# A fused sandwich block on one core: moments and weight sums moved to ScalarE, FFN weights looked up chunk by chunk beside the first FFN chunks, and the last down chunk in two passes

### What does this kernel compute?

```python
# x: (1, 2048, 256); 16 heads of 16; 64 latents; top 4; FFN width 688; lut of 16 values
def _L0_attn_ref(h, Wq, bq, Wv, bv, Wo, bo, latent_keys):      # Wk, bk do not reach the output
    Q = heads(h @ Wq.T + bq);  V = heads(h @ Wv.T + bv)
    latent = latent_keys.reshape(L, H, HD)
    logits = einsum('bhtd,lhd->bhtl', Q, latent) / sqrt(HD)
    top, idx = top_k(logits, 4);  w = softmax(top)
    weighted = einsum('bhtk,bhtkd->bhtd', w, latent rows picked by idx)
    return merge(weighted + V) @ Wo.T + bo

def _L0_ffn_ref(x, lut, gate_idx, up_idx, down_idx):
    gate = x @ lut[gate_idx].T;  up = x @ lut[up_idx].T        # (688, 256) index tables
    return (silu(gate) * up) @ lut[down_idx].T                 # (256, 688) index table

x = x + _layernorm(_L0_attn_ref(_layernorm(x), ...))
x = x + _layernorm(_L0_ffn_ref(_layernorm(x), ...))
```

### What does the change do?

x's moments: only the first group keeps `bn_stats`; for the other seven ScalarE sums x times -1/256 and then squares x minus its mean, group by group, and GpSimd makes the variance and its root. The row sums of `wo` and of the down weights are accumulated by ScalarE. The low parts of `wq`, of the latent blocks and of `wv` go from VectorE to GpSimd. The FFN index columns are laid chunk by chunk, with the down weights in pieces of their own; even gate-and-up pieces lie in bank `GU[1]`, all other pieces in down's bank `Y`. `gate_up(0, f)` waits only for its own piece (odd chunks for piece 4 too), and stands among the later look-ups. The last down chunk has 48 rows: its low weights now stand in rows 64 to 111 beside the high ones in rows 0 to 47, with a second copy of h's high part beside the first, so two passes do what three did. A one-column activation loads ScalarE's table at the start. All five engine lists are reordered. `POOL_PICKS` is empty, so the branches of `by_pool` are not taken, except that the top's shift covers 8 columns in place of 4.

```diff
-PIECES = [(a, min(PW, WALL - a)) for a in range(0, WALL, PW)]
+DOWN = KC * GUW
+PIECES = [(a, PW) for a in range(0, KC * FC * 2 * P, PW)] + [(KC * FC * 2 * P, KC * P)] \
+    + [(a, PW) for a in range(DOWN, WALL, PW)]
 NP = len(PIECES)
-FIRST_DOWN = KC * GUW // PW
+FIRST_DOWN = NC
+LAST_OWN = max(range(0, FIRST_DOWN, 2))
+POOL_PICKS = set()
...
+        def own_bank(i):
+            return i < FIRST_DOWN and i % 2 == 0
         def bank_of(i):
-            return GU[i % 2][:, :, :].rearrange("p u n -> p (u n)")
+            return (GU[1][:, :, :] if own_bank(i) else Y[:, :, :]).rearrange("p u n -> p (u n)")
+        def before_in_bank(i):
+            return max([j for j in range(i) if own_bank(j) == own_bank(i)], default=-1)
...
             def gate_up(g, f):
                 if f == 0:
                     pe.wait_ge(s_rTlo, g + 1)
-                    if g == 0:
-                        pe.wait_ge(s_flo, NP)
+                if g == 0:
+                    pe.wait_ge(s_flo, max(f, LAST_OWN if f % 2 else 0) + 1)
...
             def down(g, f):
                 if f == 0:
                     after(pe, s_y, g)
+                    if g == 0:
+                        pe.wait_ge(s_flo, NP)
                 pe.wait_ge(s_hlo, NC * g + f + 1)
+                at = DOWN + f * D
+                if f < FC:
+                    for t in range(NT):
+                        last = split3(Y[:, t, :], [w[:, f, t * P:(t + 1) * P] for w in (hhi, hlo)],
+                                      [w[:, at:at + D] for w in (fhi, flo)], f == 0 and t == 0, False)
+                else:
+                    if g == 0:
+                        pe.wait_ge(s_pad, 1)
+                    for t in range(NT):
+                        for i, w in enumerate((hhi, hlo)):
+                            last = pe.matmul(Y[:, t, :], w[:, f, t * P:(t + 1) * P], fhi[:, at:at + D],
+                                             start=False, stop=i == 1, skip_group_check=True)
...
             def look_up(i, s):
-                    after(pe, s_flo, i - 1)
+                    after(pe, s_flo, before_in_bank(i) + 1)
...
+            def first_table():
+                act.wait_ge(s_id, 2)
+                act.activation(sq["a"][:, 0, 0:1], ident[:, 0:1], ACT.Copy)
...
             def ffn_weights_lo(i):
                 for f, lo in blocks:
+                    rows, dst = (slice(0, P), flo) if f < FC else (slice(TU, P), fhi)
+                    last = act.activation(dst[rows, a + lo:a + lo + D], bank_of(i)[rows, lo:lo + D], ACT.Identity,
+                                          bias=nm_d[rows, f:f + 1])
...
+            def mean_x(g):
+                act.wait_ge(s_x[load_of(g)], 16)
+                after(act, s_ss["x"], g - 1)
+                for t in range(NT):
+                    at = NT * g + t
+                    last = act.activation(sq["x"][:, t, :], x[:, at, :], ACT.Copy, scale=-1.0 / D,
+                                          accum_out=nm[:, at:at + 1])
+                last.then_inc(s_nm, 1)
+            def squares_x(g):
+                act.wait_ge(s_nm, g)
+                squares("x", lambda t: x[:, NT * g + t, :], g, True)
...
             def h_hi(g, f):
+                if f == FC:
+                    if g == 0:
+                        act.wait_ge(s_pad, 1)
+                    act.activation(hhi[TU:TU + rows, f, :], h32[0:rows, f % 2, :], ACT.Copy)
                 first_part(hhi[0:rows, f, :], h32[0:rows, f % 2, :], s_hhi)
...
+            def centre_down(i):
+                a = PIECES[i][0]
+                act.wait_ge(s_used, STEPS * (i + 1))
+                for f, lo in down_blocks(i):
+                    act.activation(flo[:, a + lo:a + lo + D], bank_of(i)[:, lo:lo + D], ACT.Copy, scale=-1.0 / D,
+                                   accum_out=nm_d[:, f:f + 1]).then_inc(s_cen, 1)
+            def centre_wo():
+                act.wait_ge(s_wo, 16 * 3)
+                for c in range(KC):
+                    act.activation(wlo[:, 2, c, :], w32[:, 2, c, :], ACT.Copy, scale=-1.0 / D,
+                                   accum_out=nm_o[:, c:c + 1]).then_inc(s_ceno, 1)
+                for r in (0, BO_LO):
+                    act.activation(bohi[r:r + 1, :], bo32[r:r + 1, :], ACT.Copy, scale=-1.0 / D,
+                                   accum_out=nm_o[r:r + 1, KC:KC + 1]).then_inc(s_ceno, 1)
...
+            # on GpSimd; before, on VectorE (blocks_lo and wv_lo alike)
+            def wq_lo():
+                pool.wait_ge(s_whi, N_WQ)
+                low(wlo[:, 0, :, :], w32[:, 0, :, :], whi[:, 0, :, :], s_wlo["wq"])
+            def rstds_x0():
+                pool.wait_ge(s_ve["x"], 1)
+                pool.tensor_tensor(rstd["x"][:, 0:NT], ve["x"][:, 0:NT], half[:, 0:NT], ALU.pow).then_inc(s_rs["x"], 1)
...
             # TensorE's list, from the end of piece 5 on
+            look_up(5, 3)
             v(1)
+            gate_up(0, 0)
+            weigh(1)
+            weights_rest(5)
+            gate_up(0, 1)
             look_up(6, 0)
+            attn_rest(1)
             look_up(6, 1)
+            x_rest(3)
             look_up(6, 2)
+            gate_up(0, 2)
             look_up(6, 3)
```

More of the change, by code:

```diff
@@ L126, in build @@
         m8 = [sb(f"m8_{t}", [P, H, 8]) for t in range(NT)]
-        e4 = [sb(f"e4_{t}", [P, H, K_TOP]) for t in range(NT)]
+        e4 = [sb(f"e4_{t}", [P, H, 8]) for t in range(NT)]
         w4 = [sb(f"w4_{t}", [P, H, K_TOP]) for t in range(NT)]
@@ L520, in _ @@
             look_up(6, 2)
-            weights_rest(5)
+            gate_up(0, 2)
             look_up(6, 3)
-            weigh(1)
+            attn_out(1)
+            q(3)
+            weights_rest(6)
+            gate_up(0, 3)
+            q_rest(3)
             look_up(7, 0)
+            gate_up(0, 4)
             look_up(7, 1)
-            weights_rest(6)
-            x_rest(3)
+            logits(3, 0)
             look_up(7, 2)
-            attn_rest(1)
+            logits(3, 1)
             look_up(7, 3)
-            q(3)
@@ L532, in _ @@
-            attn_out(1)
+            turn_probs(2, 0)
+            gate_up(0, 5)
+            turn_residual(1)
+            turn_probs(2, 1)
+            weights_rest(7)
+            turn_x(4)
+            v(2)
             look_up(8, 0)
-            q_rest(3)
+            weigh(2)
             look_up(8, 1)
+            gate_up(1, 0)
             look_up(8, 2)
-            weights_rest(7)
+            attn_rest(2)
             look_up(8, 3)
-            logits(3, 0)
-            logits(3, 1)
+            x_rest(4)
@@ L541, in _ @@
+            gate_up(1, 1)
+            attn_out(2)
             weights_rest(8)
[L542 to L546, removed]
+            q(4)
+            gate_up(1, 2)
+            q_rest(4)
             down(0, 0)
[L548 to L551, removed]
             down(0, 1)
-            gate_up(0, 5)
+            logits(4, 0)
             down(0, 2)
+            logits(4, 1)
@@ L555, in _ @@
             down(0, 3)
[L556 to L564, removed]
-            down(0, 4)
[L566 to L573, removed]
+            turn_probs(3, 0)
@@ L574, in _ @@
+            down(0, 4)
             turn_probs(3, 1)
             turn_x(5)
-            down(1, 0)
[L577 to L583, removed]
+            down(0, 5)
+            turn_residual(2)
+            gate_up(1, 3)
+            gate_up(1, 4)
+            v(3)
+            gate_up(1, 5)
+            weigh(3)
+            down(1, 0)
             gate_up(2, 0)
             attn_rest(3)
-            down(1, 5)
+            down(1, 1)
@@ L600, in _ @@
[L600 to L608, removed]
+            v(4)
+            weigh(4)
+            down(2, 0)
+            gate_up(2, 4)
+            attn_rest(4)
+            down(2, 1)
             q(6)
             attn_out(4)
+            down(2, 2)
+            gate_up(2, 5)
+            down(2, 3)
+            logits(6, 0)
@@ L611, in _ @@
+            down(2, 4)
+            logits(6, 1)
+            turn_probs(5, 0)
+            gate_up(3, 0)
+            turn_probs(5, 1)
+            turn_x(7)
+            turn_residual(4)
+            down(2, 5)
             gate_up(3, 1)
             gate_up(3, 2)
[L613 to L621, removed]
@@ L625, in _ @@
             weigh(5)
+            gate_up(3, 3)
             down(3, 1)
+            gate_up(3, 4)
+            attn_out(5)
+            q(7)
+            down(3, 2)
+            gate_up(3, 5)
             gate_up(4, 0)
-            down(3, 2)
-            q(7)
-            attn_out(5)
             down(3, 3)
+            down(3, 4)
+            logits(7, 0)
             gate_up(4, 1)
-            logits(7, 0)
-            down(3, 4)
             logits(7, 1)
@@ L860, in _ @@
             convert(2)
+            xT_hi(1)
             logits(0, 1)
             wv_hi()
+            xT_lo(1)
             top_exps(0, 0)
+            centre_wo()
+            q_hi(1)
+            mean_x(2)
+            exps(0, 0)
```

(296 more changed lines are left out.)

730 lines of the change are left out of this document (314 added, 416 removed).

### Where does the old version spend its time?

How to read it: one execution, slowest core, us unless ns; L and a number is a source line. 1 busy time by engine, 2 the same in 40 slices (tenths; PEclk the granted TensorE clock), 3 DMA queues, 4 the chain that set the end, 5 groups by cost and what they waited for, 6 DMA issues and landing times.

```text
span 257.9 us, 6246 instructions
## 1 busy us (share of the span) xinstructions
PE 223.5 (87%) x2088; PEld 188.2 (73%) x2088; DVE 213.5 (83%) x1081; ACT 167.3 (65%) x370; POOL 157.3 (61%) x197
## 2 busy tenths in 40 slices
PE   0187674769999988999998999999999999999991
PEld 0144363435564777989887998998999899899991
DVE  5175999998998989999999999999999997246341
ACT  0539884598878777577957677687577567265431
POOL 5330367795610649887696369769938967246351
PEclk9999989599999999999999999999999999999998
DMA  6999999142200000000010100001001001001011
GB/s 165 249 224 276 277 209 224 32 108 56 84 5 3 0 3 1 0 3 5 0 41 4 41 3 0 4 0 44 3 0 43 1 3 41 3 0 44 0 41 41
DMA packets 8099, 14.69 MB, mean 57 GB/s; under 512 B 1282, under 2 KB 7044, under 8 KB 7044
## 3 DMA queue, kind: packets, MB, share of 16 engines
q1 hardware_dynamic: 8068, 14.30, 22.5%
HBM read 12.20 MB, written 2.10 MB: 55 GB/s over the span
## 4 chain that ended last, share of the span: by engine, by line
PE 61%; DVE 18%; ACT 8%; issue 5%; POOL 4%; DMA 2%; SPq 1%; POOLq 0%; DVEq 0%; ACTq 0%
PE GU L298 7%; PE GU L300 6%; PE GU L299 6%; PE GU L445 5%; DVE m L1183 5%; PE Y L298 4%; DVE marked L1193 4%; PE LP L356 4%; PE Y L299 3%; PE Y L300 3%; PE LP L365 3%; PE X L298 3%; PE X L300 3%; PE X L299 3%; DMA idx<-idx_in 2%
## 5 line engine op out<-in xcount | busy, mean ns | idle before, releaser
L298 PE MATMUL GU<-rThi,fhi 128*128 128x256 f32 x176 | 50.7, 288 | 0.8 <-ACT flo L710 0.7
L1193 DVE MATCH_REPLACE8 marked<-m,lg 128x64 f32<-128x64 f32 x256 | 50.4, 207 | 0.0
L299 PE MATMUL GU<-rTlo,fhi 128*128 128x256 f32 x176 | 49.5, 281 | 0.0
L300 PE MATMUL GU<-rThi,flo 128*128 128x256 f32 x176 | 49.4, 281 | 0.0
L1727 POOL TENSOR_TENSOR hlo<-gates,hhi 128x256 fp32r<-128x256 f32 (+1 forms) x48 | 36.3, 759 | 17.3 <-ACT hhi L700 17.0
L1720 POOL TENSOR_TENSOR pr<-pr,r 128x1024 f32<-128x1024 f32 x16 | 32.6, 2039 | 9.5 <-ACT pr L745 7.3
L1183 DVE MAX8 m<-lg 128x8 f32<-128x68 f32 x256 | 37.7, 214 | 0.5 <-ACT lg L740 0.4
L298 PEld LDWEIGHTS GU<-rThi,fhi 128*128 128x128 f32 x176 | 33.1, 188 | 2.0 <-issue 1.6
L1232 DVE TENSOR_SCALAR hot<-rep 128x2048 bf16<-128x2048 bf16 (+1 forms) x36 | 26.0, 730 | 9.9 <-ACT rep L812 9.9
L299 PEld LDWEIGHTS GU<-rTlo,fhi 128*128 128x128 f32 x176 | 33.1, 188 | 0.1
L300 PEld LDWEIGHTS GU<-rThi,flo 128*128 128x128 f32 x176 | 33.1, 188 | 0.0
(11 more groups left out here) (131 smaller groups left out, 628.7 us busy)
## 6 DMA issues: line engine op xcount, KB each, us to landing
idx<-idx_in SPq DMA_DIRECT2D x32, 256.0 KB, 10.7
out<-idx SPq DMA_DIRECT2D x8, 256.0 KB, 2.1
x<-x_in SPq DMA_DIRECT2D x1, 1024.0 KB, 17.7
x<-x_in SPq DMA_DIRECT2D x2, 256.0 KB, 4.8
x<-x_in SPq DMA_DIRECT2D x1, 512.0 KB, 13.3
idx<-idx_in SPq DMA_DIRECT2D x4, 128.0 KB, 3.2
pT<-wq_in SPq DMA_DIRECT2D x1, 256.0 KB, 6.2
pT<-lb_in SPq DMA_DIRECT2D x1, 256.0 KB, 6.2
```

Source lines behind the costliest of these rows:

```text
L298: pe.matmul(out, lh, rh, start=first, stop=False, skip_group_check=True)
L299: pe.matmul(out, lh, rl, start=False, stop=False, skip_group_check=True)
L300: return pe.matmul(out, ll, rh, start=False, stop=last, skip_group_check=True)
L1193: last = dve.match_replace(marked[t][:, h, :], m8[t][:, h, :], lg[t][:, h, 0:L], MARK)
```

### How long did it take before?

| | |
|---|---|
| median of 3 runs | 260.11 us (260.0 to 260.18) |
| the profiled execution | 259.64 us, span 257.9 us |
| PE (TensorE matmuls) busy | 223.5 us (87%) |
| DVE (VectorE) busy | 213.5 us (83%) |
| ACT (ScalarE) busy | 167.3 us (65%) |
| POOL (GpSimd) busy | 157.3 us (61%) |
| chain of waits that ended last | PE 61%, DVE 18%, ACT 8%, issue 5%, POOL 4% |

### What did the forecast say?

The prediction took TensorE to bound the kernel from about 60 us on, with holes before; gains of 4.5 (matmuls), 1.3 (table load) and 6.5 us (holes) summed to 12.3 us, giving 248 us, range 240 to 256.

### Did it help?

Run time went down by 1.8%.

The changed kernel takes 255.43 us (median of 4 runs, 255.06 to 255.55), the kernel before 260.06 us beside it: a ratio of 0.9821, 95% interval 0.9804 to 0.9838. It is faster by 4.6 us and inside the forecast range, but the forecast of 248 us was a gain of 12.1 us.

A forecast was written before the change was run, and what follows sets the result against it.

The forecast's parts named there:

- matmuls removed from the last down chunk: Last down chunk: one matmul of three goes for two tiles and eight groups, 16 x 0.282 = 4.5 us of TensorE.
- earlier table load: Start of the kernel: loading ScalarE's table early takes up to 1.3 us off the start.
- holes in TensorE's work from 20 to 60 us: TensorE idles 12.9 us from 20 to 60 us; unqueued moments and first gate-and-up chunks together were counted at 6.5 us.
- The wait for the normalised x: TensorE's wait for x, 11.6 us with one of 9.2 us, claimed to be most of the 12.9 us of holes.
- its risk: ScalarE, busy 17.73 and 12.62 us from 20 to 60 us, gets some 18 us more, much of it before 60 us.
- The step that failed: From 20 to 60 us: moments no longer queued behind the marks should close about half of 12.9 us of holes.
- Gate-and-up chunks: First chunks between look-ups were to fill some of the remaining holes, a part of the 6.5 us.
- The other side: ScalarE overfull from 20 to 70 us starves VectorE and TensorE some 8 us more: 262 us; chance of slower 0.07.

### Why was the prediction wrong in its size?

The direction and the range held: 255.4 us against 248 forecast, with 240 to 256. The gain did not: 4.6 us of 12.1. The forecast gain was a sum of 4.5 us for the matmuls removed from the last down chunk, 1.3 us for the earlier table load and 6.5 us for holes in TensorE's work from 20 to 60 us. The first and the last of these terms failed; they measured 1.1 us and about 2.8 us.

The main cause of the measured gain is that VectorE has less to do before 60 us. With x's moments alone put back on it (at a place where their input has landed), the kernel lost 2.0 us (ratio 0.9899 where the whole change has 0.9821); with the low parts of three weights and the row sums of `wo` alone put back, it lost 0.8 us (0.9853). VectorE is as busy from 20 to 60 us as before, but it gets sooner to what others wait for: the first gate-and-up matmul of the FFN starts at 74.37 us in the kernel after, at 76.02 us with the moments put back, and at 76.18 us with the low parts and sums put back. The last down chunk in two passes gave 1.1 us (0.9862 with three). Together that is 3.9 of 4.6 us, if the parts add up; no run undid them together. The other 0.7 us is within the intervals and stays open. Three things were never put back: the earlier first moments and table load, with which TensorE is busy for 9.24 us of the first 20 us instead of 7.54; the row sums of the down weights, now on ScalarE; and the layout of the look-up pieces and most of the new order of the lists.

**The two passes were priced four times too high.** The prediction took 16 matmuls at their mean duration of 0.282 us, 4.5 us. Undoing this part alone cost 1.1 us. In the timeline such matmuls last 0.28 us and start 0.12 us apart, so 16 of them are 1.9 us of a dense TensorE, less what the added copy of h costs at the end. TensorE's busy time hides such a change: it was 223.5 us with 2088 matmuls before and 224.0 us with 2072 after. The Trainium skill, "Perfetto Trace Analysis", section "Identifying the Most-Contended Engine", says that TensorE's matmul busy share is no good measure of how close a kernel is to its bound, since matmuls are pipelined. These traces agree, with 16 matmuls fewer and 0.5 us more of busy time. "TensorE: Matmul & The Clock Gate" of the Trainium skill, section "Back-to-back issue gap", gives 262 cycles at 2.4 GHz as the isolated gap of a matmul of 256 columns, by my estimate 0.109 us. The timeline's 0.12 us, at a granted clock of 1.00, lies about a tenth above it.

**The wait for the normalised x was put in the wrong place.** The prediction read 11.6 us of waits over the whole span, one of 9.2 us, as most of the 12.9 us of holes between 20 and 60 us. The waits cut by stretch show that the 9.2 us is the first transposition at the start of the kernel, and that 2.4 us lies between 20 and 60 us. The wait at the start came down to 7.1 us. From 20 to 60 us the longest waits no longer end in GpSimd's x but in ScalarE: 4.5 us until it has read the transposed probabilities out of PSUM, 3.4 us for q's low part.

**The holes closed by 2.8 us, not by 6.5.** Moments were to stop queueing behind VectorE's other work (the marks of the top-4 search), and they did. But ScalarE, at 30.4 of 40 us in that stretch, took the sums and squares and went to 38.4. The prediction had named this as its risk and counted half of the holes for it. ScalarE was not the only limit either: with the moments left out altogether, no engine doing them, ScalarE fell back to 30.8 us and the kernel gained only 1.1 us more by the ratios (1.6 us in three of four executions). VectorE was then busy for 39.3 of 40 us, and what TensorE no longer waited for ScalarE (6.4 us instead of 10.3) it waited for VectorE (4.0 us instead of none). So two engines were full one behind the other, and taking work from one paid only until the other stopped it. The step that failed is the one that let half of the holes close once the moments had left VectorE.

**Gate-and-up chunks could not fill those holes.** The prediction counted on them for a part of the 6.5 us. The first one needs the residual of group 0 and starts at 74.37 us in the kernel after (93.88 us before). The holes lay before 60 us. Where the chunks do stand they are needed: moving eight of them behind the look-ups, with the rest of the order kept, cost 9.3 us, which I had put at under 1 us.

**The hand-written early table load was worth nothing by itself.** The 1.3 us of the load did leave the place where it stood, at 9.38 us, behind the indices and ahead of the first conversion: the first one-hot tile starts at 11.55 us instead of 12.71. But without the hand-written activation the load runs at 0.71 us all the same, since the order of ScalarE's list had changed, and the time differs by 0.2 us, within the intervals. How much of the quicker start lasts to the end was not measured, so the term of 1.3 us is neither confirmed nor refuted.

**The other side** (262 us, a starved TensorE) did not come. ScalarE was overfull as that rival said, and between 20 and 60 us TensorE's waits for it grew from 7.4 to 10.3 us, but its waits for VectorE and GpSimd, 5.5 us there before, were gone.

### What carries over to other kernels?

Price a removed matmul by the distance between starts in a dense stretch, not by its mean duration, and cut a wait by stretch before you assign it to a hole. Judge how far TensorE has come by when a given matmul starts, not by its busy time: with the low parts put back, TensorE was as busy from 20 to 60 us (29.93 us against 29.91) and yet 1.8 us late at the first FFN chunk. When work moves off a full engine, look at the engine that gets it and at the one that is next in the queue, in the same stretch: the gain ends where the second of them fills up. Undo each part alone; a part put back at its old place in a list that has become quicker may meet a wait that the changed kernel does not have, as the moments, put back at their old place, met a load that landed at 36.9 us.

### What did the runs show of the hardware?

VectorE lost busy time more slowly than work: nearly 15 us of instructions left it (by their rows 7.4 us of moments, 2.0 us of low parts, 5.3 us of sums), but its busy time fell by only 10.3 us (213.5 to 203.2). Most of the rest is one-hot tiles that took longer, 822 ns in the mean instead of 730 (36 of them, 3.3 us). One case, first VectorE and then GpSimd in the kernel after:

```profile
30.89 0.70 DVE L1331 TENSOR_SCALAR hot<-rep 128x2048 bf16<-128x2048 bf16 x1
...
32.01 2.27 DVE L1331 TENSOR_SCALAR hot<-rep 128x2048 bf16<-128x2048 bf16 x1
```

```profile
31.83 1.90 POOL L1776 TENSOR_TENSOR pr<-pr,r 128x1024 f32<-128x1024 f32 x1 [3.22 <-ACT pr L786]
```

The same instruction takes 0.70 us alone and 2.27 us when it starts 0.18 us after a GpSimd product of 1.90 us; it ends 0.55 us after that product, about one instruction later. The Trainium skill, "SBUF — State Buffer", section "Who interferes with whom", says that such an instruction, where it runs in a two-port mode, and GpSimd exclude each other for a whole instruction. This pair agrees: the one-hot tile of 2.27 us did not end before the GpSimd product of 1.90 us had. So work given to GpSimd was not free for VectorE here.

TensorE's granted clock fell to 0.50 (the level of 1.2 GHz) soon after a stretch in which TensorE was nearly idle: in the kernel after it did 0.65 us of work from 30 to 33 us, and the clock stood at 0.50 from 36 to 48 us. The kernel before had its slow stretches too, at 0.71 and 0.72 in the mean from 30 to 36 us and 0.50 from 45 to 51 us, the second right after 0.59 us of work from 42 to 45 us. TensorE's busy time times the share of the clock that was missing, added up us by us to 56 us, is 3.9 us before and 4.1 us after, so by this estimate the clock explains none of the gain.
